# Attribute loads of two edge passes divided between the SyncE and ScalarE queues, two tile numbers to a register load

**Trace summary.** How to read it: one execution, slowest core, us unless ns; L and a number is a source line. 1 busy time by engine, 2 the same in 40 slices (tenths; PEclk the granted TensorE clock), 3 DMA queues, 4 the chain that set the end, 5 groups by cost and what they waited for, 6 DMA issues and landing times. The chain is left out here.

```text
span 11077.2 us, 193953 instructions
## 1 busy us (share of the span) xinstructions
PE 6723.7 (61%) x42486; PEld 4380.7 (40%) x42486; DVE 6737.7 (61%) x20836; ACT 3130.7 (28%) x10411; POOL 5879.5 (53%) x5392
## 2 busy tenths in 40 slices
PE   5666663666662377878787881122556666666664
PEld 2433432444442167777777770000222222222222
DVE  3566663455553378888888882444326666666664
ACT  1000001100000034444444440000115555555553
POOL 2666663466663056666656660000308888888883
PEclk6777776566665589999999995555557777777776
DMA  2444444233335433333333331344337878787886
GB/s 63 122 122 122 122 125 126 75 103 103 104 103 96 41 96 103 103 102 103 104 102 103 104 102 40 113 131 131 40 114 141 144 143 144 142 144 142 144 143 155
DMA packets 1104345, 1234.73 MB, mean 111 GB/s; under 512 B 336129, under 2 KB 914012, under 8 KB 1103910
## 3 DMA queue, kind: packets, MB, share of 16 engines
q0 software_dynamic: 341248, 698.20, 31.1%
q1 hardware_dynamic: 561638, 430.32, 13.9%
q10 hardware_dynamic: 201408, 105.67, 3.5%
HBM read 769.58 MB, written 467.24 MB: 112 GB/s over the span
## 5 line engine op out<-in xcount | busy, mean ns | idle before, releaser
L947 PE MATMUL psum<-L3e_prod,L3e_S 128*128 128x480 f32 x1616 | 1166.7, 842 | 931.3 <-ACT L3e_msg L909 886.7
L793 POOL DMA_INDIRECT agg<-L3e_msg,L3e_idx x808 | 1310.1, 1621 | 246.3 <-issue 215.2
L1252 POOL DMA_INDIRECT msg_Gs<-table_s,msg_mi x808 | 802.7, 993 | 1170.6 <-DMA msg_y<-direction 985.2
L547 POOL DMA_INDIRECT L0u_G<-table_short,L0u_mi x912 | 902.2, 989 | 705.2 <-ACT L0u_mi L630 373.0
L547 POOL DMA_INDIRECT L1u_G<-table_short,L1u_mi x912 | 872.5, 957 | 590.9 <-issue 260.7
L1512 PE MATMUL psum<-msg_wl,msg_RT 128*128 128x256 f32 (+2 forms) x4848 | 1137.4, 371 | 1.3 <-ACT msg_RT L1418 1.2
L784 POOL DMA_INDIRECT L3e_G<-table,L3e_mi x808 | 805.7, 997 | 519.9 <-DVE L3e_mi L815 271.3
L1253 POOL DMA_INDIRECT msg_Gd<-table_d,msg_mi x808 | 866.7, 1073 | 273.6 <-issue 273.6
L947 PEld LDWEIGHTS psum<-L3e_prod,L3e_S 128*128 128x128 f32 x1616 | 388.2, 273 | 1418.0 <-issue 1212.8
L1512 PEld LDWEIGHTS psum<-msg_wl,msg_RT 128*128 128x128 f32 (+1 forms) x4848 | 911.6, 197 | 71.0 <-ACT msg_RT L1418 12.6
L909 ACT ACTIVATE L3e_msg<-psum 128x480 f32<-128x480 f32 x808 | 457.5, 566 | 1131.6 <-DMA agg<-L3e_msg,L3e_idx 1111.3
(11 more groups left out here) (423 smaller groups left out, 16608.8 us busy)
## 6 DMA issues: line engine op xcount, KB each, us to landing
partial<-L0u_acc SPq DMA_DIRECT2D x228, 320.0 KB, 2.3
values<-msg_U ACTq DMA_DIRECT2D x202, 320.0 KB
L3e_row<-in_src_row SPq DMA_DIRECT2D x202, 256.0 KB
partial_count<-L1u_acc SPq DMA_DIRECT2D x228, 226.0 KB, 2.3
att_V<-values ACTq DMA_DIRECT2D x456, 80.0 KB, 1.9
att_V<-values SPq DMA_DIRECT2D x456, 80.0 KB, 1.9
L0u_at<-in_tile SPq DMA_DIRECT2D x912, 32.0 KB
msg_at<-in_attr SPq DMA_DIRECT2D x202, 130.0 KB
```

The costliest lines, as they stand in the source:

```text
L547: pool.indirect_dma_start(G[m][:, j, :], None, table, bass.IndirectOffsetOnAxis(mi[m][:, j:j + 1], 0)).then_inc(gathered[m], 16)
L793: pool.indirect_dma_start(agg[t], bass.IndirectOffsetOnAxis(idx[b][:, t:t + 1], 0), msg[t][:, :], None, compute_op=ALU.add).then_inc(added ...
L947: nc.tensor.matmul(AGG[t % 2][:, 0:msg_w], Sk[b][:, t, :], prod[t][:, :], start=True, stop=True).then_inc(s["agg_ready"], 1)
L1252: pool.indirect_dma_start(Gs[b][:, t, :], None, table_s, bass.IndirectOffsetOnAxis(mi[b][:, t:t + 1], 0)).then_inc(gathered[b], 16)
```

**Starting point.**

| | before |
|---|---|
| median time of three executions | 11077.48 us |
| the profiled execution | 11078.93 us |
| its span | 11077.2 us |
| share of the span, PE / DVE / ACT / POOL | 61% / 61% / 28% / 53% |
| in L0's pass, 1000 to 1650 us: busy PE / DVE / ACT / POOL | 429.64 / 392.04 / 48.28 / 399.00 us |
| in L1's pass, 2500 to 3000 us: busy PE / DVE / ACT / POOL | 340.82 / 276.04 / 41.60 / 332.53 us |
| granted TensorE clock in those two stretches | 0.72 and 0.65 |
| SyncE's waits for VectorE's running sums, 300 to 2200 us | 14.6 us in L0 (5 times), 0.3 us in L1 |

**Task.**

```python
hid = jax.nn.silu(edge_scalars @ fc_w1 * _inv(R))      # per edge, from the attributes
w = hid @ fc_w2 * _inv(FC_HID)
w1, w2, w3, w4, w5 = jnp.split(w, [64, 128, 160, 192], axis=-1)
es = h_s[edge_src]                                     # gather of node rows
ev = h_v[edge_src]
...
mid_s = jnp.concatenate([m_s1, m_s2], axis=-1)
mid_v = jnp.concatenate([m_v1, m_v2, m_v3], axis=1)
agg_s = jax.ops.segment_sum(mid_s, edge_dst, num_segments=n) * inv_nn
agg_v = jax.ops.segment_sum(mid_v, edge_dst, num_segments=n) * inv_nn
```

**Change tried.** The tile numbers of two streams are read in one register load. SyncE loads the tiles of streams 0 and 1 alone; ScalarE reads the numbers of streams 2 and 3 and issues their two loads, ahead of the Silu and the index copy of each group. SyncE's program order and buffer counts stay.

```diff
+        def load_half(engine, kind, g, m, h):
+            reached(engine, s["hid_ready"], g - RUN + 1)
+            engine.sem_inc(T["past"], 1)
+            _, tiles = nc.values_load_multi_w_load_instructions(T["unit_tile"][0:1, bass.ds(g * STREAMS + 2 * h, 2)], engines=[kind], min_val=0, max_val=S.tiles - 1)
+            for q, t in enumerate(tiles):
+                engine.dma_start(at[m][h * K:(h + 1) * K, q * P:(q + 1) * P],
+                                 attrT[bass.ds(t, 1), :, :].rearrange("o k e -> (o k) e")).then_inc(loaded[m], 16)
...
                 def load(g, i, m):
-                    reached(sp, s["hid_ready"], g - RUN + 1)
-                    sp.sem_inc(T["past"], 1)
-                    for j in range(STREAMS):
-                        t = sp.value_load(T["unit_tile"][0:1, bass.ds(g * STREAMS + j, 1)], min_val=0, max_val=S.tiles - 1)
-                        h, q = j // 2, j % 2
-                        sp.dma_start(at[m][h * K:(h + 1) * K, q * P:(q + 1) * P],
-                                     attrT[bass.ds(t, 1), :, :].rearrange("o k e -> (o k) e")).then_inc(loaded[m], 16)
+                    load_half(sp, mybir.EngineType.SP, g, m, 0)
...
                 for g in range(RUN):
                     index(g, 0, g)
+                for g in range(RUN):
+                    load_half(act, mybir.EngineType.Activation, g, g, 1)
                 for g in range(3):
                     hidden(g, g % 2)
                 with act.Fori(0, n // RUN - 1) as i:
                     for m in range(RUN):
                         g = i * RUN + m
+                        load_half(act, mybir.EngineType.Activation, g + RUN, m, 1)
                         hidden(g + 3, (m + 3) % 2)
                         index(g + RUN, i + 1, m)
```

**After the run.** Run time went down by 3.9%.

The kernel takes 10645.64 us, the median of four executions (10639.06 to 10651.92), beside 11078.81 us for the kernel before. The ratio is 0.9608, with a 95% interval of 0.9591 to 0.9625: 433 us faster. The prediction said 10760 us, with a range from 10670 us, so it had the direction and too small a gain.

What follows compares the result with a forecast made beforehand. SyncE's instructions were taken as the bound before, GpSimd's gathers after, at 5.45 us (L0) and 5.3 us (L1) a group. Savings of 227 x 0.97 = 220 us and 227 x 0.43 = 98 us, together 318 us, gave 10760 us, range 10670 to 10900 us.

Steps and rivals of the forecast that it cites:

- SyncE's instruction stream as the limit before: Both edge passes: SyncE's own instructions set the pace, 6.42 us a group in L0 and 5.73 us in L1.
- SyncE at about 3 us a group and ScalarE at some 2.3 us, neither the pace: Both passes after the change: SyncE's group shrinks to about 3 us, ScalarE takes on some 2.3 us; neither sets the pace.
- GpSimd next: Both passes: GpSimd's four gathers and gaps become the limit, 5.16 us a group in L0 and 5.03 us in L1.
- The addend: Both passes: 0.3 us a group added to GpSimd's gathers and gaps, giving 5.45 us in L0 and 5.3 us in L1.
- a perfect fit to GpSimd's issue: Both passes: case in which groups go exactly at GpSimd's issue, saving some 440 us; no chance given.
- TensorE close below at about 5 us a group, VectorE at about 4.3 us: Both passes: the engines under GpSimd's pace, TensorE at the lower clock about 5 us a group, VectorE about 4.3 us.
- Nothing outside the two passes changes: Rest of the kernel: no change in time outside L0 and L1; the whole 318 us saving comes from the passes.
- ScalarE ahead of the Silu as the danger: Both passes: ScalarE's read and issues over 5 us a group, pace say 7 us, about 11500 us; any slowdown over 0.2%: 0.04.

**Why the prediction was too low on the gain.**

**What the outcome comes from.** The kernel became 433 us faster because SyncE, which needed 6.42 us of its own instructions for a group in L0 and 5.73 us in L1, gave half of its attribute loads to ScalarE. Now the groups go at the pace of GpSimd's gathers, 5.18 and 5.17 us: four gathers of 0.989 us on the mean in L0 and 0.987 us in L1, each with the 0.30 us gap ahead of it and no other wait. With the division alone, and the tile numbers read one at a time, the kernel took 10641.2 us, the same as with the whole change. With all loads left on SyncE and only the store moved to ScalarE it took 10784.69 us: 71% of the bytes had left SyncE's queue, but L0's group got shorter by only 0.67 us, about SyncE's instructions for the store (0.62 to 0.66 us). With a gather fewer a group the kernel before did not change (11072.52 us beside 11072.7 us), and the kernel after fell to 10048.18 us.

**SyncE's instruction stream as the limit before: right.** SyncE's records show register loads, address arithmetic and DMA issues one behind the other, without a wait, in groups of 6.44 us over L0's steady part and 5.74 us over L1's.

**SyncE at about 3 us a group and ScalarE at some 2.3 us, neither the pace: right in effect, the first too small.** SyncE's loads and its store now take about 3.7 us a group in L0, as the register load of two numbers behind the store alone takes 0.89 us. ScalarE's register load and two issues take 2.38 us a group in L0 and 2.03 us in L1. Both are under 5.2 us, so the error cost nothing.

**GpSimd next: right. Its price: this is the step that failed.** The prediction took four gathers and four gaps, 5.16 us in L0 and 5.03 us in L1, and added 0.3 us "for the step to the next group and for gathers that run beside a denser VectorE", giving 5.45 and 5.3 us. Measured were 5.18 and 5.17 us. The 0.3 us had no row behind it. The kernel before has gaps of 0.5 and 0.7 us ahead of a group's first gather in L1:

```profile
2600.12 0.94 POOL L547 DMA_INDIRECT L1u_G<-table_short,L1u_mi  x1 [0.69 <-issue]
2605.32 0.94 POOL L547 DMA_INDIRECT L1u_G<-table_short,L1u_mi  x1 [0.50 <-issue]
```

After the change the gap there is 0.30 us, like any other, so these are not a cost of GpSimd's own. The addend was almost nothing in L0 (0.02 us of it appeared) and half in L1 (0.14 us), where a gather's mean rose from 957 to 987 ns. The mechanism was right, and one term of the sum was mis-sized. The prediction even named this case, "a perfect fit to GpSimd's issue would save some 440 us", and set the lower end of its range above it, at 10670 us.

Without the addend the sum is 227 x 1.26 + 227 x 0.70 = 445 us, and 11077 - 445 = 10632 us. That this comes so close to the 10645.64 us measured is in part luck: the two passes gave 411 us and not 445 us, as L1's gathers grew longer, and 26 us came from outside the passes, where the prediction had nothing. Of the 114 us between forecast and measured time some 93 us are the addend's; the rest came from outside the passes.

**TensorE close below at about 5 us a group, VectorE at about 4.3 us: both too high.** They were no terms of the sum. After the change TensorE was busy for 3.6 us a group in L0 and 3.9 us in L1, at granted clocks of 0.84 and 0.65, and VectorE for 3.9 and 3.2 us. With a gather fewer, the groups of the kernel after went at 3.95 and 3.82 us, under both bounds.

**Nothing outside the two passes changes: not borne out by the number, cause open.** The time outside the passes fell from 8309.9 to 8284.2 us. It doesn't follow the edits, though: with all loads on SyncE and paired reads it was 8283.8 us, with the division alone 8291.6 us, and over all seven profiled kernels it lay between 8276.9 and 8309.9 us. Half of the 26 us is in the attention stage.

**ScalarE ahead of the Silu as the danger: it did not come.** TensorE waited 17.3 us in all for attributes in L0, as ScalarE's register load and two issues stayed at 2.38 us a group where the prediction's danger was over 5 us.

**What to carry to other kernels.**

An engine that only issues DMAs shows no busy time on the profile's page and can still set the pace, as SyncE did here: add up its register loads, address arithmetic, issues and the gaps between them for one turn of the loop, and compare the sum with the turn. When that limit is lifted, the next one is priced from the rows of the next engine running back to back. Longer gaps that it shows while it is starved aren't added without a row for them; here they were gone afterwards. The lower end of the range belongs at or below that bare price.

Two measures against one limit don't add up: once the division had brought SyncE under GpSimd's pace, the paired reads had nothing left to save. Leaving one unit of work out, in the kernel before and in the one after, shows in two short runs whether that unit's engine holds the loop in each.

**What was not expected of the hardware.**

- A register load of two tile numbers took 0.48 us between two DMA issues, where one number took 0.27 us: it saves instructions around it and hardly any time of its own, for two loads of one number come to 0.54 us.
- The register load right behind SyncE's store of 320 KB took 0.50 us for one number and 0.88 us for two. With the store issued by ScalarE, the load in that place took 0.28 us. Whether the store's issue or its transfer slows it wasn't tried. In that kernel the group's last load took 0.50 us instead; its other three were short.
- The attention stage, the same code everywhere, took from 698 to 714 us between its first and last load of values in the profiled executions of the seven kernels, in no order that follows the changes: 701 us with the whole change and 711 us with the division alone, whose medians differ by 4 us. 13 us of the difference between the two main spans come from it. Why it varies is open, and a difference of this size can't be put down to an edit elsewhere.
